# A decoder layer in three stages: self loops written out, another GpSimd order, projections held for the last self step, and the first context prepared in the self stage

## The diff under test

The hardware loops of the self stage are replaced by Python loops. GpSimd subtracts the low halves of the weights of units 4 and 5 earlier among the mixing operations. In the last step but one of the self stage only tile 0 is projected; tiles 1 and 2 follow behind the scores of the last step, tile 3 behind its value products. The last group's projection weights and results use buffers that are free by then. The eight parts of the first context are loaded and split in the last self step, and the first weights of the cross stage are requested there. The first cross step computes k, then v, turns x through six banks, then q; the square root's and the exponential's tables are each called for by an activation of their own. In later blocks of the cross stage the reloads of the accumulator's tiles 1 and 3 stand at other places of the queue.

```diff
@@ -299,30 +304,26 @@
         self.attn_b = b + (-1) if cross else b

-def pipeline(eng, first_block, step):
-
-
-    def inner(b, steady):
-        with eng.Fori(0, 3) as i:
-            step(Step(b, i * 2 + 1, 1, steady=steady))
-            step(Step(b, i * 2 + 2, 0, steady=steady))
+def unrolled(first_block, step):
+
 
     first_block()
     step(Step(0, 0, 0, attn=False, steady=False))
-    with eng.Fori(0, BLOCKS - 1) as b:
-        inner(b, True)
-        step(Step(b, 7, 1, next_g=0, norm=True))
-        step(Step(b + 1, 0, 0, cross=True))
-    b = BLOCKS - 1
-    inner(b, False)
-    step(Step(b, 7, 1, nxt=False, steady=False))
-    step(Step(b, 8, 0, proj=False, nxt=False, steady=False))
+    for b in range(BLOCKS):
+        last = b == BLOCKS - 1
+        for g in range(1, 7):
+            step(Step(b, g, g % 2, steady=not last))
+        if not last:
+            step(Step(b, 7, 1, next_g=0, norm=True))
+            step(Step(b + 1, 0, 0, cross=True))
+    step(Step(BLOCKS - 1, 7, 1, nxt=False, steady=False))
+    step(Step(BLOCKS - 1, 8, 0, proj=False, nxt=False, steady=False))

...
-        wh = sb("sa_wh", [P, 3, D], F32R)
-        wl = sb("sa_wl", [P, 3, D], F32R)
         praw = sb("sa_praw", [P, QPG, D])
-        ph = sb("sa_ph", [P, QPG, D], F32R)
-        pl = sb("sa_pl", [P, QPG, D], F32R)
+        ph, pl = (a[:].rearrange("p (h r) n -> p h (r n)", h=QPG) for a in halves)
+        last_ph, last_pl = (a[:].rearrange("p (h r) n -> p h (r n)", h=QPG) for a in (ln.xh, ln.xl))
...
+        last_oh, last_ol = (a[:, 1:3].rearrange("p a (t x) -> p (a t) x", t=TILES // 2) for a in (wh, wl))
+
...
+        def raw_context(k):
+
+            return ln.x[:, k // 2, (k % 2) * HALF:(k % 2 + 1) * HALF]
...
+            def first_weights(u):
+                sp.wait_ge(fold_stored, 32 * (FOLDS + 1))
+                first = CH * [1, 0, 2][u]
+                sp.dma_start(f32(wh[:, u]), tile_of(w_folded_hi, first)).then_inc(next_w_loaded[u], 16)
+                sp.dma_start(f32(wl[:, u]), tile_of(w_folded_lo, first)).then_inc(next_w_loaded[u], 16)
...
                 load_factor(s, 0)
+                if s.proj and not s.nxt:
+                    sp.wait_ge(ln.turned, BLOCKS * ln.GROUPS)
+                    for k in range(KC):
+                        sp.dma_start(raw_context(k), tile_of(ctxT, k)).then_inc(context_loaded, 16)
+                if not s.proj:
+                    sp.wait_ge(u_done, s.n * U)
+                    first_weights(0)
...
-                store_factor(s, 1)
+                if s.proj:
+                    store_factor(s, 1)
...
+                        if t == TILES - 1 and not s.proj:
+                            store_factor(s, 1)
...
-            pipeline(sp, first_block, step)
+            unrolled(first_block, step)
+            sp.wait_ge(pr_done, BLOCKS * 8 * PR + 1)
+            first_weights(2)
+            first_weights(1)
...
+            def context_low(s, ks):
+                if s.proj:
+                    return
+                for k in ks:
+                    pool.wait_ge(context_hi, k + 1)
+                    nc.gpsimd.tensor_tensor(halves[1][:, k], raw_context(k), f32(halves[0][:, k]), ALU.subtract)
...
                         pool.wait_ge(p_hi, s.m * QPG + (h + 1))
-                        nc.gpsimd.tensor_tensor(pl[:, h], praw[:, h], f32(ph[:, h]), ALU.subtract
+                        ph_of, pl_of = (ph, pl) if s.proj else (last_ph, last_pl)
+                        nc.gpsimd.tensor_tensor(pl_of[:, h], praw[:, h], f32(ph_of[:, h]), ALU.subtract
                                                 ).then_inc(p_split, 1)
                 if s.proj:
                     weights(s.n, 3)
-                    mix_rows(s, 0, [0, 1, 2])
+                    mix_rows(s, 0, [0, 1])
                     weights(s.n, 4)
-                    mix_rows(s, 0, [3])
-                    mix_rows(s, 1, [0, 1])
+                    mix_rows(s, 0, [2, 3])
+                    mix_rows(s, 1, [0])
                     weights(s.n, 5)
+                    mix_rows(s, 1, [1])
                     mix_rows(s, 1, [2, 3])
                 low_factor(s, 0)
+                context_low(s, range(4))
                 if s.nxt:
                     weights(s.n + 1, 0)
                     fold_low(s)
                     weights(s.n + 1, 1)
                 low_factor(s, 1)
+                context_low(s, range(4, KC))
                 if s.nxt:
                     weights(s.n + 1, 2)
 
-            pipeline(pool, first_block, step)
...
-                def project(t):
+                def project(t, m=m):
                     if not s.attn:
                         return
+                    last = m == BLOCKS * 8 - 1
+                    ph_of, pl_of = (last_ph, last_pl) if last else (ph, pl)
+                    oh_of, ol_of = (last_oh, last_ol) if last else (oh, ol)
                     if t == 0:
                         pe.wait_ge(p_split, m * QPG + 2 * QPG)
                         pe.wait_ge(o_split, m * QUADS + 2 * QUADS)
@@ -661,21 +701,31 @@
                         pe.wait_ge(pr_free, m * PR + (2 * t + half + 1))
                         cols = slice(half * HALF, (half + 1) * HALF)
                         ins = three_passes(nc, pr_ps[half][:],
-                                           [(oh[:, t, h * P:(h + 1) * P], ol[:, t, h * P:(h + 1) * P],
-                                             ph[:, h, cols], pl[:, h, cols]) for h in range(QPG)])
+                                           [(oh_of[:, t, h * P:(h + 1) * P], ol_of[:, t, h * P:(h + 1) * P],
+                                             ph_of[:, h, cols], pl_of[:, h, cols]) for h in range(QPG)])
                         ins.then_inc(pr_done, 1)
 
                 scores()
+                if not s.proj:
+                    project(1, m - 1)
+                    project(2, m - 1)
                 unit(0)
                 unit(1)
                 unit(2)
                 turn_v()
                 unit(3)
                 mix_values()
+                if not s.proj:
+                    project(3, m - 1)
                 unit(4)
-                project(0)
-                project(1)
-                unit(5)
+                if s.nxt or not s.proj:
+                    project(0)
+                    project(1)
+                    unit(5)
+                else:
+                    unit(5)
+                    project(0)
+                    return
                 if s.norm:
 
                     pe.wait_ge(o_split, m * QUADS + 2 * QUADS)
...
@@ -749,10 +799,21 @@
                 def out_weights(hs):
                     if not s.attn:
                         return
-                    act.wait_ge(pr_done, m * PR + 1)
+                    if s.proj:
+                        act.wait_ge(pr_done, m * PR + 1)
+                    else:
+                        act.wait_ge(u_done, n * U)
                     for h in hs:
                         act.wait_ge(praw_loaded[h], n * 16)
-                        nc.scalar.activation(ph[:, h], praw[:, h], ACT.Copy).then_inc(p_hi, 1)
+                        nc.scalar.activation((ph if s.proj else last_ph)[:, h], praw[:, h], ACT.Copy).then_inc(p_hi, 1)
+
+                def context_high(ks):
+                    if s.proj:
+                        return
+                    act.wait_ge(context_loaded, 16 * KC)
+                    act.wait_ge(pr_done, m * PR + 1)
+                    for k in ks:
+                        nc.scalar.activation(halves[0][:, k], raw_context(k), ACT.Copy).then_inc(context_hi, 1)
 
                 def exps():
                     if not s.attn:
@@ -764,22 +825,28 @@
                     if not s.attn:
                         return
                     act.wait_ge(o_done, m + 2)
-                    nc.scalar.activation(quad_part(oh, q), quad_bank(q), ACT.Copy).then_inc(o_hi, 1)
+                    nc.scalar.activation(quad_part(oh[:] if s.proj else last_oh, q), quad_bank(q), ACT.Copy).then_inc(o_hi, 1)
 
                 exps()
                 out_weights([0, 1])
                 copy_unit(0)
                 out_weights([2, 3])
+                if not s.proj:
+                    high_factor(0)
                 copy_unit(1)
                 copy_unit(2)
                 copy_v()
                 copy_unit(3)
                 for q in range(QUADS):
                     high_o(q)
-                high_factor(0)
+                if s.proj:
+                    high_factor(0)
+                else:
+                    context_high(range(4))
                 copy_unit(4)
                 high_fold()
                 high_factor(1)
+                context_high(range(4, KC))
                 if s.norm:
                     ln.deviations(act, s.b + 1)
                 copy_unit(5)
...
@@ -825,6 +892,8 @@
                     dve.wait_ge(soft_steps, done + TOPPED)
```

(133 more changed lines are left out.)

30 lines of the change are left out of this document (15 added, 15 removed).

## The computation

```python
def attn(tokens, weight_qkv, weight_proj):      # causal, S = 16, 128 sequences
    qkv = einsum('sbh,ph->sbp', tokens, weight_qkv).reshape(S, B, 8, 6, 128)
    ...
    return einsum('sbe,he->sbh', softmax(q @ k.T * 128 ** -0.5 + causal) @ v, weight_proj)

def xattn(q, k, v, ...):                         # 16 heads, dk = 16, 4 streams m
    qh, kh, vh = (interfere(proj(a, W, b)) for a, W, b in ...)
    weights = softmax(einsum('bhqdm,bhkdm->bhqkm', qh, kh) / sqrt(dk), axis=3)
    return einsum('bhqkm,bhkdm->bhqdm', weights, vh).reshape(b, s, dm) @ Wo.T + bo

def ffn(x, ...):
    W_eff = U_top * relu(S_top * alpha + beta) @ Vh_top + U_tail * S_tail @ Vh_tail + delta
    return einsum('bsi,oi->bso', x, W_eff) + bias

x = x + attn(layernorm(x), ...)
x = x + xattn(layernorm(x), ctx, ...)
x = x + ffn(layernorm(x), ...)
```

## The kernel as it stood

| | |
|---|---|
| time, median of 3 | 3353.17 us (3350.82 to 3353.92) |
| the profiled execution | 3353.8 us, its span 3352.1 us |
| TensorE busy | 3207.4 us, 96% |
| GpSimd busy | 1641.5 us, 49% |
| VectorE busy | 1410.9 us, 42% |
| ScalarE busy | 1210.5 us, 36% |
| granted TensorE clock, mean | 0.985 of full speed |
| DMA | 536.23 MB, mean 160 GB/s |
| instructions | 48808 |

### One profiled run, no edit

The page is one execution under the profiler, slowest core; times in us unless marked ns, Lnnn a source line. Parts: engine busy times, 40 slices in busy tenths (PEclk is TensorE's granted clock), DMA queues, the critical chain, the costliest instruction groups (busy, mean ns, idle before and its releaser), DMA issues. The chain is left out here.

```text
span 3352.1 us, 48808 instructions
## 1 busy us (share of the span) xinstructions
PE 3207.4 (96%) x18212; PEld 2580.7 (77%) x18212; DVE 1410.9 (42%) x2264; ACT 1210.5 (36%) x2433; POOL 1641.5 (49%) x1032
## 2 busy tenths in 40 slices
PE   7999999999999999999999969999999999998999
PEld 6777777778777777788888747777777777776787
DVE  3232242222242223233232235676666666664453
ACT  3233242232232322333333225565555555552100
POOL 4767667677676676765445333333333333331000
PEclk9999999999999999999999979999999999998999
DMA  5333344333344433435445256768768777765142
GB/s 190 101 119 114 124 138 146 119 114 105 126 131 147 131 103 116 144 101 201 150 133 162 93 208 213 230 200 256 219 204 254 232 211 246 236 189 206 66 143 76
DMA packets 176885, 536.23 MB, mean 160 GB/s; under 512 B 21704, under 2 KB 21832, under 8 KB 176728
## 3 DMA queue, kind: packets, MB, share of 16 engines
q1 hardware_dynamic: 174424, 525.65, 49.4%
q10 hardware_dynamic: 2304, 8.39, 0.6%
HBM read 433.29 MB, written 100.66 MB: 159 GB/s over the span
## 5 line engine op out<-in xcount | busy, mean ns | idle before, releaser
L53 PE MATMUL sa_u<-sa_ln_xh,sa_wh 128*128 128x512 f32 x1536 | 610.0, 397 | 38.0 <-POOL sa_wl L513 33.6
L54 PE MATMUL sa_u<-sa_ln_xl,sa_wh 128*128 128x512 f32 x1536 | 599.8, 390 | 0.0
L55 PE MATMUL sa_u<-sa_ln_xh,sa_wl 128*128 128x512 f32 x1536 | 599.1, 390 | 0.0
L513 POOL TENSOR_TENSOR sa_wl<-sa_wraw,sa_wh 128x1024 fp32r<-128x1024 f32 x192 | 459.9, 2400 | 170.3 <-ACT sa_wh L701 170.3
L563 POOL TENSOR_TENSOR sa_pl<-sa_praw,sa_ph 128x1024 fp32r<-128x1024 f32 x128 | 320.8, 2536 | 430.0 <-ACT sa_ph L755 430.0
L1163 POOL TENSOR_TENSOR ca_probs<-ca_probs,ca_inv 128x512 f32<-128x512 f32 x256 | 266.8, 1051 | 538.2 <-DVE ca_inv L1530 538.1
L850 DVE TENSOR_TENSOR sa_acc<-sa_pr,sa_acc 128x512 f32<-128x512 f32 x256 | 176.9, 691 | 774.5 <-PE sa_pr L55 774.5
L53 PE MATMUL sa_pr<-sa_ph,sa_oh 128*128 128x512 f32 x1024 | 403.0, 394 | 4.7 <-POOL sa_pl L563 4.4
L54 PE MATMUL sa_pr<-sa_pl,sa_oh 128*128 128x512 f32 x1024 | 404.2, 395 | 0.0
L55 PE MATMUL sa_pr<-sa_ph,sa_ol 128*128 128x512 f32 x1024 | 398.8, 389 | 0.0
L53 PEld LDWEIGHTS sa_u<-sa_ln_xh,sa_wh 128*128 128x128 f32 x1536 | 289.0, 188 | 114.2 <-POOL sa_wl L513 44.2
(11 more groups left out here) (215 smaller groups left out, 5778.8 us busy)
## 6 DMA issues: line engine op xcount, KB each, us to landing
sa_wraw<-in_wqkv SPq DMA_DIRECT2D x192, 512.0 KB, 3.7
sa_praw<-in_wproj SPq DMA_DIRECT2D x128, 512.0 KB, 3.7
three_wh<-w_folded_hi SPq DMA_DIRECT2D x96, 512.0 KB, 5.8
three_wl<-w_folded_lo SPq DMA_DIRECT2D x96, 512.0 KB, 6.8
ca_kstack<-k_parts SPq DMA_DIRECT2D x192, 128.0 KB, 3.4
ca_qstack<-q_parts SPq DMA_DIRECT2D x96, 256.0 KB, 5.4
ca_owraw<-in_wo SPq DMA_DIRECT2D x32, 512.0 KB, 3.8
sa_raw<-in_w_turned SPq DMA_DIRECT2D x24, 512.0 KB, 6.5
```

The source lines that it names most:

```text
L53: nc.tensor.matmul(out, ah, bh, start=(first and i == 0), stop=False)
L54: nc.tensor.matmul(out, ah, bl, start=False, stop=False)
L55: ins = nc.tensor.matmul(out, al, bh, start=False, stop=(last and i == len(parts) - 1))
L513: nc.gpsimd.tensor_tensor(wl[:, u % 3], wraw[:, u % 3], f32(wh[:, u % 3]), ALU.subtract).then_inc(w_split, 1)
```

## Timing with the edit

New time over old: 0.9773, so faster.

The changed kernel takes 3276.55 us (3273.27 to 3283.99) against 3353.55 us in the same rounds: a ratio of 0.9773, interval 0.9757 to 0.9789. TensorE is busy 3196.7 us (98%), the mean granted clock is 0.992, and the program has almost the same work (18212 matmuls in both).

What follows compares the result with a forecast made beforehand. TensorE, busy 96% of the span, was taken to bound the kernel. Gains of 30, 8, 17, 17 and 1 us sum to 73 us, kept as 70, giving 3283 us, range 3262 to 3310.

Steps and rivals of the forecast that it cites:

- other places of the accumulator's reloads: Later blocks of the cross stage: spreading the accumulator reloads changes little, 1 us.
- The GpSimd order: Looped self steps: low halves of units 4 and 5 ahead of two mixing operations each end TensorE's waits, 30 us.
- The loops: Looped self steps: four gaps ahead of the scores, 11.8 us, taken for loop turns; writing loops out gives 8 us.
- The last self step: Softmax and split of the last self step: three held tiles fill the idle time and the clock stays up, 17 us.
- three tiles, 16.5 us of matmuls: Last self step: two held tiles cover the softmax, one the split of the result, 5.5 us each.
- The cross start: Last self accumulation to first cross scores, 55.3 us before: early context and weights and the new order save 17 us together.
- The first turn of x: Cross start: the first turn, 28.8 us behind the last accumulation before, should come some 12 us earlier.
- the loads of x would stand at the head of the queue: Cross start: with context split and first weights requested beforehand, the x1 loads come first in the queue.
- a lighter queue behind q: Cross start: only q is left behind the turns and its stacks meet a lighter queue, 5 us more.
- The rival: 32 self steps: fetching the unrolled program costs 3 us each, 96 us, time about 3380 us; chance of slower 0.04.

## Review

### Why the prediction was right, and where its terms were off

The time measured, 3276.55 us, lies in the range of 3262 to 3310 us, 6 us below the forecast of 3283 us. It is a closer hit than its terms were: the self steps gave more than was counted for them, and the last self step and the cross start less. The main cause of the gain is the stretch of repeated self steps: it gave 50.7 of the 80.4 us by which the profiled execution became shorter. Two things made it: TensorE's wait for GpSimd's low half in each of 24 steps fell away (33.6 us of waits became 3.1 us), and so did its stalls at the two backward turns of the block loop (11.8 us became 0.2 us). The other parts gave 13.7 us (last self step), 13.6 us (start of the cross stage) and 2.5 us (the rest). For the other places of the accumulator's reloads 1 us was forecast; the rest cannot decide it, as executions of the same code differ by up to 7.6 us there.

**The GpSimd order: the right wait, read well.** The prediction took 30 us for moving the low half of unit 4's weights ahead of two mixing operations. Before, that low half ended at 633.47 us and TensorE, idle for 1.42 us, went on at 633.52 us; after, the step shrank by 1.5 us. With this edit alone every mixing step away from the turns of the block loop fell from 59.4 to 57.9 us. 24 of the steps mix, and in each one such wait went. Alone the edit saved 24.7 us by the last step; on top of the written-out loops it saved 33.6 us, which is 24 times 1.4 us. The steps that mix no weights stayed at 58.4 us and kept seven short waits, 3.1 us of the 33.6 us. GpSimd does the same work in the same total time (1641.5 and 1643.4 us busy): only the place of one operation in its order changed.

**The loops: the mechanism was right, the size too small.** 8 us were counted for the gaps that no semaphore explained, though these gaps were 11.8 us by themselves. With the loops of all engines written out and nothing else, the kernel took 3331.63 us against 3350.78 us, and with those of TensorE alone 3335.87 us; by the last self step they had saved 16.3 and 14.5 us. Each turn of the block loop cost TensorE 6.6 us (a step of 66 us against 59.3 us), twice in the run. Writing out the small loop of two steps gave nothing: 58.36 us a step inside it, 58.35 us without.

The Trainium skill, page "Runtime: NRT & Kernel Launch", section "Instruction fetch mechanics", says that a taken branch to code outside the window that the engine holds must fetch the target first, and that TensorE's window is larger than that of the others. This trace agrees in kind: TensorE's turn back over two steps cost nothing and the one over eight steps did, and the stall of the long turn shows as two waits with no releaser, 2.64 and 3.43 us. That the other engines' windows are smaller is shown by no run here.

**What no term of the sum held: the two edits give more together.** The order alone saved 24.7 us by the last step and the written-out loops alone 16.3 us, 41 us in all, where the changed kernel saved 50 us. In a block's last step the loops also make a weight tile land late: ScalarE waits 2.7 to 3.7 us for it with loops and 1.1 to 1.7 us without. In the kernel before TensorE comes late itself, and the wait is hidden; once the order is mended, it comes to light as up to 1.8 us of TensorE's time at a block's end, 4.5 us in all, and the stalls at the turns grow from 11.8 to 13.8 us. These two are 6.3 of the 9 us; the others were not traced. Why the tile lands late stays open. SyncE's own loop cannot be all of it: with the loop of TensorE alone written out and SyncE's kept, ScalarE's wait fell to 1.66 and 1.42 us in two of the three blocks and stayed at 3.38 us in the third. The prediction took 38 us for both edits where 50 us came; this is the term that was most off, and it was off on the cautious side.

**The last self step: 17 us foretold, 13.7 us found.** The hole during the softmax was there as read, and with no tile held back the changed kernel took 3289.96 us, 13.4 us more. The step that was off is that three tiles, 16.5 us of matmuls, were counted in full: TensorE stood idle for only 12.8 us there, 8.4 us for the softmax and 4.4 us for the low halves of the output weights, so they could fill no more than that. They filled 10.4 us of it. The other 2.4 us are a new wait: VectorE scales the factor ahead of the softmax and stands 4.18 us for that tile's DMA, so the softmax and the addition of the first held tile start late, and the bank of the next projection comes free late. The remaining 3.3 us came from the clock, for which the sum had only 0.5 us: the granted clock of the stretch rose from 0.79 to 1.00, and the matmuls that were there before, 28.05 us of busy time, took 24.8 us (41.15 less 16.4). So 10.4 and 3.3 us make the 13.7 us.

**The cross start: 17 us foretold, 13.6 us found, in other shares.** The first turn of x was expected 12 us earlier and came 9.7 us earlier: 19.1 us behind the last accumulation instead of 28.8 us. The deviations gave 6.0 us of that, as they no longer stand behind the second half of the context and the table load: VectorE waited 6.41 us for them before and 0.36 us after. The statistics started only 2.9 us earlier. That the loads of x would stand at the head of the queue was wrong: 2 MB of weights are requested just ahead of them, where before it was 1 MB of weights and 1 MB of context, and DMA runs at 389 GB/s with all engines busy in that stretch. That this is what holds x back is likely, but it was not tried. About 1 us more lies between the start of the normalisation and the first turn (0.88 against 1.92 us). The other 5 us were expected from a lighter queue behind q. That step was wrong: from the copy of q to the scores it is 11.46 us after and 11.15 us before. Its last 6.4 us keep all DMA engines busy in both kernels, at only 216 GB/s after and 232 GB/s before, with the stacking transfers and the loads requested behind them. What was gained instead, 4.2 us, is the shorter time from the first turn to the copy of q (11.2 us against 15.3 us), with six banks for the turns and nothing but q behind them; no run separates these two. With the context split in the cross stage again the kernel took 3295.77 us, 19.2 us more. 12.3 us of that lie between the last accumulation and the first cross scores, where the new order puts k and v ahead of the turns and both wait for the split: that order pays only together with the early context.

**The rival did not happen.** The way to a slower kernel was that fetching the written-out program would cost some 3 us a step and bring the time to about 3380 us. Fetching it cost nothing that shows: the instruction queue moved 2.33 MB instead of 1.80 MB, and no step became longer.

### What to carry to other kernels

Where the busiest engine waits a little in every step, look at which operation of the late engine ends just as the wait ends, and move only that one forward: here moving one subtraction ahead of two mixing operations gave 1.5 us a step with no work saved. A wait that is hidden by another comes out when the other goes, so edits that each look small should be measured together as well as one by one. Independent matmuls held back for a softmax fill the idle time that is there, not their own length (12.8 us here, for 16.4 us of matmuls); what the clock gives comes on top (3.3 us here). Before counting on them check that the engine that frees their banks isn't itself parked behind a transfer.

### What was not expected of the hardware

A backward turn over eight self steps cost TensorE 6.6 us, while a turn over two steps cost less than 0.1 us. Ahead of the first cross scores, with the transfers that stack keys and queries and the loads behind them, the DMA engines' busy share was 1.04 while they moved 216 GB/s, where the loads of weights and x moved 389 GB/s at a share of 1.00, so a full busy share says nothing of the bytes. The packets were 2.2 KB in the mean in the first stretch (627 in 6.4 us) and 3.6 KB in the second (650 in 6 us), so the engines handled nearly as many packets per us, 98 and 108. The table load of ScalarE took 1.28 us in every place; the Trainium skill, page "ScalarE: Activation LUTs", section "What ACT_TABLE_LOAD costs", gives about 1283 ns for it, and the trace agrees.
